# A graph layer with a mixture of experts on one core: the down projection on plain float32 operands

## The edit

The down weights and the transposed activations are kept as they are, in float32, in one tile each. The three matmuls of a product become one on float32 operands. The weights are loaded straight into dn_t, and the rounding and the remainders go; the bias product stays on float32r.

```diff
-            dn_hi = tile(nodes, "dn_hi", [P, KG, D], f32r)
-            dn_lo = tile(nodes, "dn_lo", [P, KG, D], f32r)
+            dn_t = tile(nodes, "dn_t", [P, KG, D])
...
-            gT_hi = tile(nodes, "gT_hi", [P, KG, P], f32r)
-            gT_lo = tile(nodes, "gT_lo", [P, KG, P], f32r)
+            gT_t = tile(nodes, "gT_t", [P, KG, P])
...
             for k in range(KG):
-                if k >= 3:
-                    sp.wait_ge(S["dn_ready"], k - 2)
-                sp.dma_start(out_t[:, k % 3, :], dn_rows[:, k, :]).then_inc(dn_loaded[k % 3], 16)
+                sp.dma_start(dn_t[:, k, :], dn_rows[:, k, :]).then_inc(S["dn_loaded"], 16)
...
-                act.activation(gT_hi[:, :, :].rearrange("p k e -> p (k e)"), tp[:, 0:G], ACT.Copy
+                act.activation(gT_t[:, :, :].rearrange("p k e -> p (k e)"), tp[:, 0:G], ACT.Copy
...
-            for k in range(3):
-                dn_round(k)
...
-            for k in range(3, KG):
-                dn_round(k)
...
-                dve.tensor_copy(wT[:, :], tp[0:KB, G:G + P])
-                dve.tensor_tensor(out=gT_lo[:, :, :].rearrange("p k e -> p (k e)"), in0=tp[:, 0:G],
-                                  in1=gT_hi[:, :, :].rearrange("p k e -> p (k e)").bitcast(f32),
-                                  op=ALU.subtract).then_inc(S["glo_ready"], 1)
+                dve.tensor_copy(wT[:, :], tp[0:KB, G:G + P]).then_inc(S["glo_ready"], 1)
...
-            for k in range(3):
-                dn_split(k)
...
-            for k in range(3, KG):
-                dn_split(k)
...
                 for g in range(KG):
-                    product(dp, gT_hi[:, g, :], gT_lo[:, g, :], dn_hi[:, g, :], dn_lo[:, g, :],
-                            0, D, g == 0, False)
+                    for c in range(2):
+                        pe.matmul(dp[:, c * HALF:(c + 1) * HALF], gT_t[:, g, :],
+                                  dn_t[:, g, c * HALF:(c + 1) * HALF], start=g == 0, stop=False)
...
-            pe.wait_ge(S["dn_ready"], KG + 1)
+            pe.wait_ge(S["dn_loaded"], 16 * KG)
+            pe.wait_ge(S["ob_ready"], 1)
```

More of the change, by code:

```diff
@@ L196, in build @@
             var_ready rstd_ready logit_ready e_ready scale_ready
-            dnhi_ready dn_ready consts_loaded ob_zero rinv_ready expy_ready norm_ready xn_ready
+            dn_loaded ob_ready consts_loaded ob_zero rinv_ready expy_ready norm_ready xn_ready
             t_done xhi_n xlo_n gate_done up_done pu_free p1_ready th_ready glu_ready v_done
@@ L203, in build @@
         w_loaded = [sem(f"w_loaded{i}") for i in range(KD)]
-        dn_loaded = [sem(f"dn_loaded{i}") for i in range(3)]
         idx_loaded = [sem(f"idx_loaded{i}") for i in range(2)]
@@ L544, in _ @@
             xnT(0)
-            def dn_round(k):
-                act.wait_ge(dn_loaded[k % 3], 16 * (k // 3 + 1))
-                act.activation(dn_hi[:, k, :], out_t[:, k % 3, :], ACT.Copy).then_inc(S["dnhi_ready"], 1)
-            for k in range(3):
-                dn_round(k)
             front(1, 1)
@@ L848, in _ @@
                                      in1=ob_hl[32:KB, :].bitcast(f32), op0=ALU.mult, op1=ALU.subtract
-                                     ).then_inc(S["dn_ready"], 1)
+                                     ).then_inc(S["ob_ready"], 1)
             def step(t, u, turn):
```

## The computation

```python
def ffn(x, ...):                                   # after a layernorm
    scores = softmax(x @ gate_w + gate_b)
    weights, indices = top_k(scores, 2)
    p1 = einsum('btd,ndh->nbth', x, w1) + b1       # n: 8 routed, 2 shared experts
    p2 = einsum('btd,ndh->nbth', x, w2) + b2
    glu = silu(p1) * p2
    out = einsum('nbth,nhd->nbtd', glu, w3) + b3   # the down projection
    return out_shared.mean(axis=0) + sum(weights * out_routed[indices])
x = x + gnn(layernorm(x)); x = x + ffn(layernorm(x))
```

## The kernel as it stood

| | before |
|---|---|
| median of 3 runs | 2972.11 us (2971.47 to 2973.11) |
| the profiled execution's own time | 2971.4 us |
| its span in the trace | 2969.7 us |
| granted TensorE clock, mean | 0.996 |
| busy: PE / PEld | 98% / 81% |
| busy: DVE / ACT / POOL | 64% / 24% / 24% |

### Profiler output for the unedited kernel

One profiled execution on the slowest core, in us unless ns is written; L12 is line 12 of the kernel. 1 busy time (PEld: TensorE's weight loads), 2 busy tenths in 40 slices (PEclk: granted clock), 3 DMA queues, 4 the chain that ended last, 5 costly groups with the idle time before them and its releaser, 6 DMA issues.

```text
span 2969.7 us, 43508 instructions
## 1 busy us (share of the span) xinstructions
PE 2896.4 (98%) x14568; PEld 2404.4 (81%) x14568; DVE 1894.9 (64%) x5056; ACT 722.7 (24%) x1092; POOL 713.3 (24%) x649
## 2 busy tenths in 40 slices
PE   4999999999999988999999999999999999999999
PEld 3888888888888867888888888888888888888887
DVE  8666666666666636666666666666666666666664
ACT  3222222232222323222222222222222222222221
POOL 5555554555545530000000000000000000000010
PEclk9999999999999999999999999999999999999999
DMA  4444545555556551121111211111111111111111
GB/s 143 132 140 125 148 138 142 152 135 156 150 146 160 146 141 52 56 69 61 56 57 56 67 64 56 56 57 65 65 57 55 56 63 65 57 55 57 63 64 34
DMA packets 126782, 268.68 MB, mean 90 GB/s; under 512 B 49105, under 2 KB 64081, under 8 KB 126768
## 3 DMA queue, kind: packets, MB, share of 16 engines
q0 software_dynamic: 50448, 124.64, 16.2%
q1 hardware_dynamic: 76320, 143.88, 14.0%
HBM read 185.76 MB, written 124.71 MB: 105 GB/s over the span
## 4 chain that ended last, share of the span: by engine, by line
PE 96%; issue 2%; DMA 1%; DVE 1%; ACT 0%; POOL 0%; SPq 0%; POOLq 0%; DVEq 0%
PE pu L887 36%; PE hp L887 30%; PE dp L887 18%; PE agg L905 5%; PE tp L932 2%; PE tp L955 2%; PE dp L966 2%; PE e_sum L907 0%; PE tp L956 0%; DMA w_raw<-in_w 0%; DMA acc_t<-acc,where_t 0%; DMA where_e<-where,edge_idx 0%; DMA acc<-result,add_idx 0%; DMA src_keys<-in_keys 0%; DVE stats L616 0%
## 5 line engine op out<-in xcount | busy, mean ns | idle before, releaser
L887 PE MATMUL pu<-up_hi,xnT_hi 128*128 128x264 f32 (+1 forms) x1896 | 582.6, 361 | 4.7 <-DVE xnT_lo L749 4.7
L887 PE MATMUL pu<-up_lo,xnT_hi 128*128 128x264 f32 (+1 forms) x1896 | 576.8, 358 | 0.0
L887 PE MATMUL pu<-up_hi,xnT_lo 128*128 128x264 f32 (+1 forms) x1896 | 575.9, 358 | 0.0
L429 POOL DMA_INDIRECT acc_t<-acc,where_t x79 | 93.6, 1185 | 1431.7 <-DMA where_t<-where 1369.7
L887 PE MATMUL hp<-w_hi,aggT_hi 128*128 128x512 f32 x1264 | 404.6, 401 | 0.0
L887 PEld LDWEIGHTS pu<-up_hi,xnT_lo 128*128 128x128 f32 x1896 | 357.2, 188 | 56.8
L887 PEld LDWEIGHTS pu<-up_lo,xnT_hi 128*128 128x128 f32 x1896 | 357.4, 188 | 55.4
L887 PE MATMUL hp<-w_hi,aggT_lo 128*128 128x512 f32 x1264 | 397.3, 395 | 0.0
L887 PE MATMUL hp<-w_lo,aggT_hi 128*128 128x512 f32 x1264 | 397.2, 395 | 0.0
L887 PEld LDWEIGHTS pu<-up_hi,xnT_hi 128*128 128x128 f32 x1896 | 352.1, 189 | 53.9 <-DVE xnT_lo L749 5.4
L887 PEld LDWEIGHTS hp<-w_lo,aggT_hi 128*128 128x128 f32 x1264 | 237.6, 188 | 57.8
(11 more groups left out here) (121 smaller groups left out, 3958.9 us busy)
## 6 DMA issues: line engine op xcount, KB each, us to landing
acc<-result SPq DMA_DIRECT2D x79, 520.0 KB, 4.9
x<-in_x SPq DMA_DIRECT2D x79, 512.0 KB, 3.6
out<-out_t SPq DMA_DIRECT2D x78, 512.0 KB, 3.8
up_raw<-in_up SPq DMA_DIRECT2D x38, 136.0 KB, 4.8
src_keys<-in_keys SPq DMA_DIRECT2D x79, 64.0 KB, 2.9
w_raw<-in_w SPq DMA_DIRECT2D x8, 512.0 KB, 9.9
out_t<-in_dn SPq DMA_DIRECT2D x5, 512.0 KB, 5.7
edge_idx<-in_idx SPq DMA_DIRECT2D x79, 2.0 KB, 1.7
```

Of the source, the lines that this page charges most:

```text
L429: pool.indirect_dma_start(out=acc_t[:, u, :], out_offset=None, in_=acc, in_offset=bass.IndirectOffsetOnAxis(ap=where_t[u][:, :], axis=0), ...
L887: mm = pe.matmul(out_ap[:, c0:c1], left, right[:, c0:c1], start=s, stop=e)
```

## On the chip

Change in run time: +4.6%.

| | before | after |
|---|---|---|
| median (4 runs each, side by side) | 2971.95 us | 3109.47 us (3109.08 to 3110.01) |
| ratio | | 1.0462, 95% interval 1.0449 to 1.0475 |
| the profiled execution's span | 2969.7 us | 3108.3 us |
| granted TensorE clock, mean | 0.996 | 0.995 |
| busy PE / PEld / DVE / ACT | 98 / 81 / 64 / 24% | 98 / 73 / 59 / 23% |

A forecast was written before the change was run, and what follows sets the result against it. The prediction took TensorE to bound the node stage: +153 us for float32 matmuls in the down projection, less about 2 us once at the start, some +151 us, 3123 us; it predicted 3124 us, range 3105 to 3152.

The forecast's parts named there:

- What bounds the stage: Node stage: TensorE bounds it, PE holding 96% of the span; removed VectorE and ScalarE work runs beside it, so doesn't count.
- The price from the aggregate's records: Down projection: a 512-column float32 matmul takes 0.875 us (0.86 to 0.91), scaled from 128-column matmuls of two 0.111 us records.
- The term of +153 us: Down projection: ten float32 matmuls take 8.75 us against 6.81 us for 30 float32r, 1.94 us more a tile, times 79.
- the sum of 3123 us: Whole kernel: +153 us in the down projection less about 2 us once at the node stage's start, some +151 us.
- Four times the cadence: Down projection: a 512-column float32 matmul at four times the float32r step of 0.227 us, 0.91 us; +181 us in all.
- The return at the start: Start of node stage: removing two dn splits (2.35 us) on VectorE ahead of the third tile's front returns about 2 us once.
- The way to the other side: Down projection: float32 matmuls at the transposes' rate, 0.40 us, save 2.9 us a tile, near 2750 us; faster given 0.05.

## Afterwards

### Why the prediction was right in its direction and range, and which steps missed

The cause of the 137.5 us is the price of a float32 matmul on TensorE, which bounds the node stage. A float32 matmul of 512 columns takes 0.858 us, in two records of 0.429 us; the three float32r matmuls it replaces take 0.681 us. That is 1.77 us more for the ten of them in each of 79 tiles. With the matmuls swapped alone, and all splitting kept, the kernel took 3111.43 us, against 2971.63 us before and 3109.47 us with the full change. What inside the float32 form makes it dearer, more passes over the columns or slower ones, stays open.

- **What bounds the stage.** The prediction took TensorE's time to count alone, with the VectorE and ScalarE work beside it worth nothing per tile. That held in the run of the tiles: VectorE's busy share fell from 64% to 59%, and removing the splitting returned 2.0 us in all. At two places outside that run it did not hold, as the last but one point shows.
- **The price from the aggregate's records.** The prediction took a float32 price from the aggregate of the edge stage, where a 128-column matmul is two records of 0.111 us, and scaled it by columns to 0.89 us; with 0.86 and 0.91 us as other values, it put 0.875 us in the sum. The mechanism held, and the size was high: 0.858 us, at the lowest of the three. The term of +153 us measured +139 us (79 x 1.76), and this is nearly all by which the sum of 3123 us missed 3109.5 us. Even with the lowest price the sum gave some 3112 us; the result lies in the range because its lower end, 3105 us, was set below that. Part of the excess fits a cost per record that the scaling multiplied with the columns. Cutting the last four of five depth slices into 256-column pieces shows the size of such a cost: 16 more records a tile cost 0.04 us, 2.5 ns each, and 2.2 us for the kernel. Eight records of 128 columns in place of two of 512 would by that cost 0.015 us of the 0.032 us between 0.89 and 0.858; the rest is not explained.
- **Four times the cadence.** The highest of the three values was four times the step of a float32r matmul, 0.91 us. A float32 record of 512 columns lasts 0.429 us, close to twice a float32r matmul (0.227 us), and there are two of them: 3.8 times. With a fourth float32r product added to the kernel before, it took 3152.94 us, 181.3 us more, so four float32r matmuls are dearer than the float32 one, and three are cheaper. The Trainium skill, FP8 and Floating Point Precision, section TensorE Precision Notes, counts true FP32 as four passes through the array, the low-by-low product among them; the trace fits that in time, with 0.858 us as four times 0.215 us, but no run here counts the passes or looks at the numbers that each multiplies.
- **The return at the start: a step that missed.** The down weights dn are split on VectorE just ahead of the work that prepares the third tile's normalised rows (its front). The prediction held that taking two of these splits (2.35 us) away returns about 2 us. PE's wait ahead of the third tile's transposes fell by 0.8 us only, from 2.0 to 1.2, and hardly any of that came from the splits of dn. The rows of ScalarE and PE at that place show it, with VectorE's gT_lo subtraction, which made the low half of the activations, from the chain of waits. Before:

```profile
1157.73 0.27 PE L956 MATMUL tp<-ident,x_w_hl 128*64 128x128 f32 x1
1156.99 1.24 ACT L521 ACTIVATE xn<-x,affine 128x1024 f32<-128x1024 f32 x1 [6.29 <-DVE affine L743]
1158.14 0.69 ACT L531 ACTIVATE gT_hi<-tp 128x640 fp32r<-128x640 f32 x1
1159.14 0.74 DVE gT_lo L756
```

  and after:

```profile
1158.38 0.27 PE L931 MATMUL tp<-ident,x_w_hl 128*64 128x128 f32 x1
1155.36 1.25 ACT L516 ACTIVATE xn<-x,affine 128x1024 f32<-128x1024 f32 x1 [6.30 <-DVE affine L730]
1158.69 0.70 ACT L526 ACTIVATE gT_t<-tp 128x640 f32<-128x640 f32 x1 [2.08 <-PE tp L931]
```

  Before, the copy of the transposed activations (gT_hi) follows directly on xn, so VectorE's front held it. But it held it by some 0.2 us only: xn ends at 1158.23, and TensorE's transposes that the copy also needs end, by their row, at 1158.00. After, xn is done 1.6 us earlier, and ScalarE then idles 2.08 us for those transposes. By the chain, 0.74 of the 0.8 us are the gT_lo subtraction, which no longer stands between that copy and the next transposes. The same removal saved 0.7 us ahead of the last down projection (wait 1.8 to 1.1 us). The prediction had put that subtraction at nothing. That the two came to 1.5 us, and all removed splitting to 2.0 us, close to the 2 us forecast, is luck: it is other work, in part at another place.
- **The way to the other side.** The rival was that float32 matmuls run at the rate of the float32 transposes, one record each, 0.40 us for 512 columns. The down projection shows two records a matmul and 0.858 us.

### What to carry to other kernels

Where TensorE bounds the kernel, price a form by the time that its columns take, not by its count of instructions: ten float32 matmuls took 8.59 us, thirty float32r ones 6.82 us. Take the price of a form from another line of the same trace that uses it, as the aggregate gave float32 here to within 4% by plain scaling; but what a swap costs is a difference of two prices, and 0.89 for 0.858 us makes that difference 18% too large (0.209 for 0.177 us). Work removed from another engine returns only up to the next link in the wait, here some 0.2 us of 2.35, so read what would end that wait next before counting its full length.

### What the runs showed of the hardware that was not expected

A quarter of a float32 matmul is a little shorter than a float32r matmul over the same columns: 0.429 / 2 = 0.215 us for 512 columns against 0.227 us in the down projection, both at a granted clock of 1.00, the level of 2.4 GHz. The number of weight loads does not explain it. In the kernel with 256-column pieces each float32 record has its own load and takes 0.216 us, so loads come there as often as with float32r, where one record with its load takes 0.227 us. The Trainium skill, TensorE: Matmul & The Clock Gate, section "Wait — 56ns, not 53.3ns?", gives 215.7 ns from start to start at 512 columns with the array warm; a quarter of the float32 matmul agrees with that, and the float32r matmuls here do not, at 227 ns. What takes the other 12 ns or so in float32r was not tried.
